# Opening of a fused graph-convolution, LSTM and attention kernel: LSTM weights loaded and prepared one per loop body, in a buffer of their own

**Trace summary.** The page is one execution under the profiler, slowest core; times in us unless marked ns, Lnnn a source line. Parts: engine busy times, 40 slices in busy tenths (PEclk is TensorE's granted clock), DMA queues, the critical chain, the costliest instruction groups (busy, mean ns, idle before and its releaser), DMA issues.

```text
span 510.4 us, 9567 instructions
## 1 busy us (share of the span) xinstructions
PE 466.7 (91%) x3268; PEld 373.4 (73%) x3268; DVE 365.5 (72%) x774; ACT 367.9 (72%) x966; POOL 230.3 (45%) x255
## 2 busy tenths in 40 slices
PE   5899999989999999999999997789999999998860
PEld 5789899867778899998888785556676667676550
DVE  1667877887677787777656666678888888886613
ACT  2588888886768667666666644399988998999860
POOL 0013443453445435243421442423678877855754
PEclk9989999999999999999999998999999999999955
DMA  7301111100000000000000000000111121120002
GB/s 202 109 21 57 45 41 41 43 0 1 0 1 1 1 1 0 2 0 1 0 1 1 1 21 21 22 21 22 41 46 42 51 76 44 43 64 23 22 24 59
DMA packets 28393, 15.49 MB, mean 30 GB/s; under 512 B 928, under 2 KB 27840, under 8 KB 28352
## 3 DMA queue, kind: packets, MB, share of 16 engines
q1 hardware_dynamic: 28000, 14.81, 10.3%
q10 hardware_dynamic: 352, 0.15, 0.1%
HBM read 10.76 MB, written 4.19 MB: 29 GB/s over the span
## 4 chain that ended last, share of the span: by engine, by line
PE 75%; DVE 11%; ACT 6%; POOL 3%; issue 3%; DMA 1%; SPq 0%; POOLq 0%; DVEq 0%; ACTq 0%
PE bank L533 14%; PE bank L534 14%; PE bank L535 14%; PE bank L740 6%; PE bank L726 4%; PE bank L701 3%; PE bank L755 3%; PE bank L564 3%; PE bank L693 2%; PE bank L554 2%; PE bank L544 2%; ACT probs L929 2%; PE bank L715 2%; PE bank L686 2%; DVE z L1152 2%
## 5 line engine op out<-in xcount | busy, mean ns | idle before, releaser
L895 ACT ACTIVATE gate<-bank,gate_bias 128x512 f32<-128x512 f32 (+1 forms) x182 | 112.6, 666 | 13.0 <-PE bank L535 11.9
L929 ACT ACTIVATE probs<-bank,neg_max 128x128 f32<-128x128 f32 x256 | 91.1, 391 | 13.4 <-DVE neg_max L1077 13.2
L898 ACT ACTIVATE cell_tanh<-cell 128x512 f32<-128x512 f32 (+1 forms) x50 | 30.6, 613 | 68.3 <-DVE cell L1060 62.0
L533 PE MATMUL bank<-state_hi,wih_lo 128*128 128x512 f32 (+1 forms) x182 | 71.3, 392 | 0.0
L534 PE MATMUL bank<-state_lo,wih_hi 128*128 128x512 f32 (+1 forms) x182 | 71.1, 391 | 0.0
L535 PE MATMUL bank<-state_hi,wih_hi 128*128 128x512 f32 (+1 forms) x182 | 71.1, 391 | 0.0
L446 POOL TENSOR_TENSOR cell<-gate,cell 128x512 f32<-128x512 f32 (+1 forms) x32 | 43.0, 1345 | 61.4 <-ACT gate L895 61.2
L929 ACT ACTIVATION_READ_ACCUMULATOR probs<-bank,neg_max 128x1 f32 x256 | 58.7, 229 | 0.0
L533 PE MATMUL bank<-hid_hi,whh_lo 128*128 128x512 f32 (+1 forms) x128 | 49.2, 384 | 0.2 <-DVE hid_lo L1071 0.2
L534 PE MATMUL bank<-hid_lo,whh_hi 128*128 128x512 f32 (+1 forms) x128 | 49.1, 384 | 0.0
L535 PE MATMUL bank<-hid_hi,whh_hi 128*128 128x512 f32 (+1 forms) x128 | 48.8, 381 | 0.0
(11 more groups left out here) (116 smaller groups left out, 1088.3 us busy)
## 6 DMA issues: line engine op xcount, KB each, us to landing
xr<-in_x SPq DMA_DIRECT2D x32, 256.0 KB, 2.9
out_dram<-res SPq DMA_DIRECT2D x16, 256.0 KB, 2.4
state<-in_L_gnn_Whh SPq DMA_DIRECT2D x1, 768.0 KB, 10.6
wqkv<-in_L_gnn_W SPq DMA_DIRECT2D x1, 192.0 KB, 6.7
wg<-in_L_gnn_Wg ACTq DMA_DIRECT2D x2, 64.0 KB, 2.6
bg_rows<-in_L_gnn_bg SPq DMA_DIRECT2D x2, 64.0 KB, 4.7
adj_nat<-in_adj SPq DMA_DIRECT2D x1, 64.0 KB, 2.0
b_raw<-in_L_gnn_bih ACTq DMA_DIRECT2D x1, 8.0 KB, 3.5
```

Source lines behind the costliest of these rows:

```text
L533: pe.matmul(out_bank, lo, x_hi, start=first, stop=False)
L895: act.activation(columns(gate[j.turn][k], p), columns(bank[:, j.banks + k, :], p), GATE_FUNCTION[k], bias=gate_bias[:, 4 * (p - 1) + k:4 * ...
L898: act.activation(columns(cell_tanh[j.turn], p), columns(cell[j.side], p), ACT.Tanh).then_inc(tanh_done, 1)
L929: e = act.activation(probs[h][:, b, :], bank[:, S_BANK[h], batch(b)], ACT.Exp, bias=neg_max[:, h, b:b + 1], accum_out=den[q][:, b * HEADS ...
```

**Timings so far.**

| What | Before |
|---|---|
| median of 3 runs | 510.24 us (510.01 to 511.81) |
| profiled execution, its own time | 512.17 us |
| profiled execution, span of the profile | 510.4 us |
| TensorE matmul (PE) busy | 466.7 us, 91% |
| ScalarE (ACT) busy | 367.9 us, 72% |
| VectorE (DVE) busy | 365.5 us, 72% |
| chain that ended last, share of PE | 75% |
| mean granted TensorE clock | 0.967 |

**Task.**

```python
# x [64, 128, 128], adj [128, 128]
h = relu(einsum('ts,bsh->bth', adj, x @ Wg0 + bg0))
h = relu(einsum('ts,bsh->bth', adj, h @ Wg1 + bg1))
for p in range(1, 5):
    nw = 128 // p
    wins = h[:, :nw * p, :].reshape(64 * nw, p, 128)
    # gates: x_t @ Wih[p-1].T + h @ Whh[p-1].T + bih[p-1] + bhh[p-1]
    last = lstm_last(Wih[p-1], Whh[p-1], bih[p-1], bhh[p-1], wins)
    h = h.at[:, arange(nw) * p + (p - 1), :].set(last.reshape(64, nw, 128))
x = layernorm(x + h)
x = layernorm(x + masked_attention(x, W, adj))
```

**Modification.** The raw weights get a tile of their own, `w_raw`, and one transfer and one semaphore each, issued between the loads of x. Weight n is turned, and split, in body n+1, over one PSUM bank; bodies 0 to 7 are unrolled, and the loop runs over bodies 8 to 15. The two bias products move behind `times_wg0` of bodies 0 and 1, each with its own load's semaphore; the cast of `wg1` moves into body 1. On ScalarE `relu1` stands ahead of the cast of the weight, on VectorE the split stands behind `low1`. The p = 1 gates of group 0 wait for one weight, and the first job of the LSTMs for all seven.

```diff
@@ -198,9 +198,7 @@
         bias1 = sb(gcn_mem, "bias1", [P, 1, P])
 
 
-        raw = state[:].rearrange("k t b -> k (t b)")[:, 0:2 * MAX_SKIP * 4 * P].rearrange(
-            "k (w p q r) -> k w p q r", w=2, p=MAX_SKIP, q=4)
-        wih_raw, whh_raw = raw[:, 0], raw[:, 1]
+        w_raw = sb(gcn_mem, "w_raw", [P, 2 * MAX_SKIP - 1, 4, P])
         b_raw = sb(gcn_mem, "b_raw", [4 * MAX_SKIP, 2, P])
         b_sum = sb(gcn_mem, "b_sum", [4 * MAX_SKIP, P])
         ax = [sb(gcn_mem, f"ax{q}", [P, GB * STEPS]) for q in range(2)]
@@ -244,7 +242,8 @@
 
 
         half_made, var1_done, var2_done = sem("half_made"), sem("var1_done"), sem("var2_done")
-        adj_in, gcn_weights_in, wih_in, whh_in = sem("adj_in"), sem("gcn_weights_in"), sem("wih_in"), sem("whh_in")
+        adj_in, wg0_in, wg1_in, bg0_in, bg1_in = (sem(s) for s in ("adj_in", "wg0_in", "wg1_in", "bg0_in", "bg1_in"))
+        w_in = [sem(f"w_in{n}") for n in range(2 * MAX_SKIP - 1)]
         lstm_biases_in, qkv_weights_in = sem("lstm_biases_in"), sem("qkv_weights_in")
         x_in = [sem(f"x_in{q}") for q in range(2)]
         zeroed, ident_made, ident_bf_made = sem("zeroed"), sem("ident_made"), sem("ident_bf_made")
@@ -278,8 +277,8 @@
             sem(s) for s in ("s_mm", "max_done", "exp_done", "pT_mm", "pT_done", "pv_mm"))
 
         QUADS = 2 * MAX_SKIP - 1
-        quads = [(wih_raw, wih_hi, wih_lo, p) for p in range(MAX_SKIP)] + \
-                [(whh_raw, whh_hi, whh_lo, p) for p in range(MAX_SKIP - 1)]
+
+        quads = [(wih_hi, wih_lo, p) for p in range(MAX_SKIP)] + [(whh_hi, whh_lo, p) for p in range(MAX_SKIP - 1)]
 
         def group_states(buffer, g):
 
@@ -318,25 +317,23 @@
         def batch(b):
             return slice(b * P, (b + 1) * P)
 
-        AX_BANK, XW_BANK, AH_BANK, HW_BANK, GATE1_BANK, W_BANK = 0, 1, 2, 3, (4, 5, 6), (7, 4, 5, 6)
+        AX_BANK, XW_BANK, AH_BANK, HW_BANK, GATE1_BANK, W_BANK = 0, 1, 2, 3, (4, 5, 6), 7
         BIAS_BANK = (4, 5)
 
         def graph_schedule(engine, body):
 
 
-            for g in range(4):
+            for g in range(QUADS + 1):
                 body(g, g % 2)
-            with engine.Fori(0, (GROUPS - 4) // 2) as i:
+            with engine.Fori(0, (GROUPS - QUADS - 1) // 2) as i:
                 for side in range(2):
-                    body(i * 2 + (4 + side), side)
+                    body(i * 2 + (QUADS + 1 + side), side)
             for g in range(GROUPS, GROUPS + 4):
                 body(g, g % 2)
 
-        def weight_quads(g):
-
-            if not isinstance(g, int) or g > 2:
-                return ()
-            return ((), (0, 1, 2), (3, 4, 5, 6))[g]
+        def weight_quad(g):
+
+            return g - 1 if isinstance(g, int) and 1 <= g <= QUADS else None
 
         def lstm_schedule(engine, job, between):
 
@@ -370,15 +367,21 @@
                 sp.dma_start(xr[q][:], x_groups[g]).then_inc(x_in[q], 16)
 
             load_x(0, 0)
-            sp.dma_start(bg0_rows[:], bg0.partition_broadcast(P)).then_inc(gcn_weights_in, 16)
-            sp.dma_start(bg1_rows[:], bg1.partition_broadcast(P)).then_inc(gcn_weights_in, 16)
+            sp.dma_start(bg0_rows[:], bg0.partition_broadcast(P)).then_inc(bg0_in, 16)
             load_x(1, 1)
-            sp.dma_start(wih_raw, Wih.rearrange("p (q r) k -> r p q k", r=P)).then_inc(wih_in, 16)
-            sp.dma_start(whh_raw[:, 0:MAX_SKIP - 1], Whh[1:MAX_SKIP].rearrange("p (q r) k -> r p q k", r=P)).then_inc(whh_in, 16)
-            sp.dma_start(wqkv[:], Wqkv).then_inc(qkv_weights_in, 16)
-            with sp.Fori(0, GROUPS // 2 - 1) as i:
-                for q in range(2):
-                    load_x(i * 2 + (2 + q), q)
+
+            def load_weights(n):
+                source, p = (Wih, n) if n < MAX_SKIP else (Whh, n - MAX_SKIP + 1)
+                sp.dma_start(w_raw[:, n], source[p].rearrange("(q r) k -> r q k", r=P)).then_inc(w_in[n], 16)
+
+            load_weights(0)
+            sp.dma_start(bg1_rows[:], bg1.partition_broadcast(P)).then_inc(bg1_in, 16)
+            for g in range(2, GROUPS):
+                load_x(g, g % 2)
+                if g <= QUADS:
+                    load_weights(g - 1)
+                if g == QUADS + 1:
+                    sp.dma_start(wqkv[:], Wqkv).then_inc(qkv_weights_in, 16)
 
             def load_again(g):
                 if not exists(g):
@@ -558,6 +561,8 @@
 
                 if not exists(g):
                     return
+                if isinstance(g, int) and g == 0:
+                    pe.wait_ge(wg0_in, 16)
                 pe.wait_ge(ax_copied, g + 1)
                 reach(pe, pre0_done, g)
                 for b in range(GB):
@@ -578,7 +583,7 @@
                 if not exists(g):
                     return
                 if isinstance(g, int) and g == 0:
-                    pe.wait_ge(w_lo_done, QUADS)
+                    pe.wait_ge(w_lo_done, 1)
                     pe.wait_ge(bias_done, 1)
                 pe.wait_ge(lo1_done, g + 1)
                 reach(pe, gate1_done, g * 3)
@@ -586,28 +591,28 @@
                     product(bank[:, GATE1_BANK[n], :], wih_hi[0][:, k, :], wih_lo[0][:, k, :], h1_hi[q][:], h1_lo[q][:], True,
                             True).then_inc(gate1_mm, 1)
 
+            def turn_biases(g):
+
+                if not isinstance(g, int) or g > 1:
+                    return
+                pe.wait_ge((bg0_in, bg1_in)[g], 16)
+                left, right = ((adjT, bg0_rows), (bg1_rows, adjT))[g]
+                pe.matmul(bank[:, BIAS_BANK[g], 0:P], left[:], right[:], start=True, stop=True).then_inc(prep_pe, 1)
+
             def turn_weights(g):
-                if isinstance(g, int) and g == 0:
-
-                    pe.wait_ge(gcn_weights_in, 64)
-                    for bias_bank, left, right in ((BIAS_BANK[0], adjT, bg0_rows), (BIAS_BANK[1], bg1_rows, adjT)):
-                        pe.matmul(bank[:, bias_bank, 0:P], left[:], right[:], start=True, stop=True).then_inc(prep_pe, 1)
-
-                for n in weight_quads(g):
-                    raw, p = quads[n][0], quads[n][3]
-                    if n == 0:
-                        pe.wait_ge(prep_dve, 2)
-                        pe.wait_ge(wih_in, 16)
-                        pe.wait_ge(bias_sum, 1)
-                        pe.transpose(bank[:, W_BANK[0], 0:4 * MAX_SKIP], b_sum[:],
-                                     ident[0:4 * MAX_SKIP, 0:4 * MAX_SKIP]).then_inc(bias_mm, 1)
-                        pe.wait_ge(bias_done, 1)
-                    if n == MAX_SKIP:
-                        pe.wait_ge(whh_in, 16)
-                    reach(pe, w_lo_done, n - 3)
-                    for k in QUARTERS:
-                        mm = pe.transpose(bank[:, W_BANK[n % 4], k * P:(k + 1) * P], raw[:, p, k, :], ident[:])
-                    mm.then_inc(wT_mm, 1)
+                n = weight_quad(g)
+                if n is None:
+                    return
+                if n == 0:
+                    pe.wait_ge(bias_sum, 1)
+                    pe.transpose(bank[:, W_BANK, 0:4 * MAX_SKIP], b_sum[:],
+                                 ident[0:4 * MAX_SKIP, 0:4 * MAX_SKIP]).then_inc(bias_mm, 1)
+                    pe.wait_ge(bias_done, 1)
+                pe.wait_ge(w_in[n], 16)
+                reach(pe, w_lo_done, n)
+                for k in QUARTERS:
+                    mm = pe.transpose(bank[:, W_BANK, k * P:(k + 1) * P], w_raw[:, n, k, :], ident[:])
+                mm.then_inc(wT_mm, 1)
 
             def graph_body(g, q):
                 r = (q + 1) % 2
@@ -616,6 +621,7 @@
                 turn_weights(g)
                 adj_h(g - 1, r)
                 times_wg0(g, q)
+                turn_biases(g)
                 pass1_gates(g - 3, r)
 
             graph_schedule(pe, graph_body)
@@ -625,6 +631,7 @@
                 p = j.p
                 if j.number == 0:
                     pe.wait_ge(pre1_done, GROUPS)
+                    pe.wait_ge(w_lo_done, QUADS)
                 if p == 2 and j.step == 0 and j.part == 0:
                     pe.wait_ge(pass1_done, (j.half + 1) * (HALF // GB))
                 if j.number > 1 and not j.shared:
@@ -811,14 +818,12 @@
 
         @block.scalar
         def _(act):
-            act.dma_start(wg0[:], Wg0).then_inc(gcn_weights_in, 16)
-            act.dma_start(wg1[:], Wg1).then_inc(gcn_weights_in, 16)
+            act.dma_start(wg0[:], Wg0).then_inc(wg0_in, 16)
+            act.dma_start(wg1[:], Wg1).then_inc(wg1_in, 16)
             act.dma_start(b_raw[:, 0, :], bih.rearrange("p (q r) -> (p q) r", r=P)).then_inc(lstm_biases_in, 16)
             act.dma_start(b_raw[:, 1, :], bhh.rearrange("p (q r) -> (p q) r", r=P)).then_inc(lstm_biases_in, 16)
             act.wait_ge(ident_made, 1)
             act.copy(ident_bf[:], ident[:]).then_inc(ident_bf_made, 1)
-            act.wait_ge(gcn_weights_in, 64)
-            act.copy(wg1_hi[:], wg1[:]).then_inc(wg1_hi_done, 1)
 
             def copy_ax(g, q):
                 if not exists(g):
```

(52 more changed lines are left out.)

**Predicted.** TensorE bounds the graph stage from body 4; wait, clock, bias rows and turns, less 1.5 us given back, start body 4 about 5 us earlier. Bodies 4 to 7 return 1.9, leaving about 3: 507.3 us, between 505.3 and 510.3.

**After the run.** The edit saved 0.51% of the run time.

| What | Before | After |
|---|---|---|
| median | 510.98 us (7 runs, 510.01 to 512.84) | 508.37 us (7 runs, 507.37 to 509.24) |
| ratio, 95% interval | | 0.9949 (0.9929 to 0.9969) |
| profiled execution, its own time | 512.17 us | 509.24 us |
| span of the profile | 510.4 us | 507.4 us |
| mean granted TensorE clock | 0.967 | 0.977 |

The kernel became faster by 2.6 us, 0.5%. The mean clock is not the opening's alone: the granted clock also reads 0.50 near 310 and 330 us and from 488 us to the end before, and near 329 and 485 us and from 492 us on after.

A forecast was written before the change was run, and what follows sets the result against it.

The forecast's parts named there:

- TensorE as the limit: From body 4 on TensorE is busy throughout, so gains lie before body 4's start at 31.40 us; it stays limit through the LSTMs.
- The wait of 1.88 us in body 3 goes.: With one weight in body 2 instead of four, the second hidden product no longer waits 1.88 us.
- The lower clock behind that wait goes, about 1.9 us.: The drop to granted clock 0.84 should go: about 1.9 us for two groups of eight matmuls and the first gates.
- Four turns leave the stretch and come back in bodies 4 to 7, 1.9 us.: Four of seven turns leave the stretch before body 4, winning 1.9 us; bodies 4 to 7 grow to about 5.95 us.
- Without the wait for the bias rows body 0 is about 1 us earlier.: ScalarE stood still until 7.90 for the bias rows; without that, body 0 comes about 1 us earlier.
- The longer chain through one bank and the casts gives back 1.5 us in bodies 1 to 3.: Inside bodies 1 to 3 the longer one-bank chain and the casts cost some 1.5 us of the gain.
- the way to the other side: Thinner bodies 1 to 3 keep TensorE's clock low; some six groups of eight matmuls take 0.8 us more each: near 512.5 us.

**Why the prediction came out as it did.**

The forecast was 507.3 us, about 3 us less, with TensorE as the limit and the gain made in bodies 0 to 3 (body g of the pipeline takes up group g of the 16), so that body 4 starts near 26 instead of 31.40 us. Measured were 508.37 us, 2.6 us less, and 508.51 beside 511.65 us, 3.1 less, when timed again; body 4 started at 27.37. The direction and the place were right, and the size within the spread of the two timings.

**The main cause is the spread of the seven weights over bodies 1 to 7.** With the spread alone, and the bias rows left at the head, the kernel took 508.45 and, again, 508.53 us beside 508.37 and 508.51 us for the whole change. With the bias rows moved alone it took 513.32 us against 512.16 us before: nothing gained. In the traces the spread shows in bodies 2 and 3, which became 1.11 and 3.38 us shorter. Which part of the spread does it (the single transfers, the turns, the splits, or the new order on ScalarE and VectorE) no run separates.

- *The wait of 1.88 us in body 3 goes.* It went: the loading of the weight behind it waits 0.32 instead of 2.07 us, since VectorE has one weight's rest to form ahead of `low_ah` instead of four.
- *The lower clock behind that wait goes, about 1.9 us.* Right, and shown by itself: with the wait filled by products that nobody reads, and nothing else changed, the granted clock stayed at 1.00 instead of 0.50 to 0.55, and body 3 took 8.17 instead of 9.80 us, 1.63 less. With the whole change body 3 takes 6.42 us. The Trainium skill's "TensorE: Matmul & The Clock Gate", section "HAM oscillation — how this bites in real kernels", says that long idle gaps of TensorE return its clock to half rate; the filled wait agrees that idle time does it, but the gap here was shorter than those the section warns of, and the measurement decides.
- *Four turns leave the stretch and come back in bodies 4 to 7, 1.9 us.* Right: those four bodies grew from 21.88 to 23.63 us, by 1.75; a body takes 33.28 - 27.37 = 5.91 us, 5.95 was forecast. ScalarE and VectorE had the room.
- *Without the wait for the bias rows body 0 is about 1 us earlier.* **This term failed.** ScalarE's first copy of the adjacency product did start at 6.89 instead of 8.10 and body 1 at 9.89 instead of 10.64, but body 2 started at 16.92 instead of 16.46: nothing of it was left. With the weights spread and the bias rows left at the head, body 1 started later, at 11.21 and 10.67 in two traces, and body 2 earlier, at 15.69 and 15.62, against 16.92 and 16.37 in two traces of the whole change.
- *The longer chain through one bank and the casts gives back 1.5 us in bodies 1 to 3.* The sum was near, the reason was not. Body 2 became 1.11 us shorter, and body 3 has one wait of 0.32 us. What gave time back was TensorE's half speed at the start (eight matmuls in about 1.9 instead of 1.06 us), which lasted until 16.1 us instead of about 13.3: one weight's turns took 1.12 instead of 0.60 us, and two groups of eight matmuls 1.92 and 1.49 instead of 1.06, together 0.52 + 0.86 + 0.43 = 1.8 us. The prediction had a half speed kept up by thinner bodies 1 to 3 as the way to the other side, and put the time at 512.5 us for it, some 5 us more. A third of that came, and the thin bodies are not shown to be the reason: with the spread alone they are as thin, and half speed ended at 11.2 and around 13 us.

That half speed costs real time: with products that nobody reads in TensorE's waits of the first 13 us, the changed kernel took 505.95 us, and body 8 started at 47.21 instead of 51.00 and 50.41. The Trainium skill's "TensorE: Matmul & The Clock Gate", section "Part 1: The HAM clock gate (the "warmup" mystery)", says that half rate is the state TensorE starts from and that activity ends it; the traces agree, with 2.04 to 2.05 us for the first eight matmuls in all seven without such products ahead of them, and 1.47 us with them. It also says that the moment varies between runs, and the kernel with the spread alone shows it: it left half speed at 11.2 us in one trace, around 13 in another.

The estimate of 3 us was thus made of right terms for the spread, about 1 us too much for the bias rows, and a loss of the right size for a wrong reason; that the loss came out near was luck. In the traces the opening won 2.28 us by the start of body 8, against about 3 by the forecast's sum, and the 0.7 us behind it lies within what the traces scatter there (456.4 to 457.3 us). Open is whether the late bias rows lengthen the half-speed start: two traces of the whole change have it (body 8 at 51.00 and 50.41, against 49.67 and 49.62 with the spread alone), the median times do not.

**What to carry to other kernels.**

Work that is only needed later should be dealt out one piece per loop body rather than done in a lump in the pipeline's fill: here the lump cost a wait of 1.88 us and, behind it, 1.6 us of lower clock, while the same turns cost 0.44 us each in bodies bound by TensorE. Price a wait of TensorE together with what the clock does after it, and test that price by filling the wait with products that nobody reads. An earlier first step of a pipeline is worth nothing until it is shown to arrive at the point where the engine that sets the pace stops waiting: moving the bias rows made body 1 start 0.75 us earlier and body 2 no earlier. And compare more than one trace: the kernel before took 509.4 to 513.5 us in 37 executions, a range wider than the gain.

**What the runs showed of the hardware.**

- The granted clock of the profile does not show the half speed at the start. In the first 16 us after the change it reads 1.00 throughout, while eight matmuls take 1.92 us, the same as in the stretch of the kernel before that reads 0.50 (1.92 us for eight at 27.43). At the start the level, 1.2 or 2.4 GHz, has to be read from durations.
- A wait of nearly the same length does not always bring the clock down: behind 1.88 us idle in body 3 it fell, and behind 1.95 us with the bias rows moved alone; behind 1.75 to 1.77 us idle ahead of the last p = 1 gates, 100 to 109 us into the kernel, it stayed at 1.00 in all eight traces. What decides is not shown.
- The executions of one kernel fall into groups by their mean granted clock. Of 37 of the kernel before, the 22 with 0.967 to 0.971 took 511.27 to 513.45 us, the 15 with 0.974 to 0.978 took 509.40 to 511.18 us.
- The 1 MB load of `Wih`, queued behind smaller ones, took 8.9 us in the trace of the kernel before and 9.8 us in the trace with the wait filled, which has the same order of loads. It also took 9.8 us with the bias rows moved alone, where it landed at about 13.2 us, as a wait of 1.64 us of TensorE ended.
